# Dropping the filler products of TensorE in a two-layer decoder, all but the first 18

### Which function is being tuned?

```python
# layer 0
x = layernorm(x + causal_attention(x))          # 16 heads of 8, rope, rms norm of q and k
x = layernorm(x + cross_attention(x, ctx))      # 16 heads of 8
x = layernorm(x + bit_linear_ffn(x))            # ternary weights, depthwise conv of 3, 512 hidden
# layer 1
x = layernorm(x + window_and_latent_attention(x))   # window 32, 64 latents, two gates
x = layernorm(x + wide_attention_and_ff(x, ctx))    # 16 heads of 64, one shared K and V, gated ff
x = layernorm(x + shared_expert(x) + routed_expert(x))  # 8 experts, the best one taken
```

### What does the change do?

The table of places keeps only its first entry. Every keep_warm call looks its place up with a default of 0, so it issues nothing, and the wait in it is skipped as well.

```diff
-FILL = {
-    'start': 18, ('stacks', 0): 6, ('stacks', 1): 1, (0, 0, 0): 14, (0, 0, 1): 8, (0, 0, 5): 8,
-    ('ffn', 1): 6, ('ffn', 2): 24, ('window', 0): 8, ('to_wide', 0): 2, ('to_wide', 1): 30,
-    'sum5': 8, 'logits': 8, 'norm': 16,
-}
+FILL = {'start': 18}
```

### What did one profiled run look like?

The page is one execution under the profiler, slowest core; times in us unless marked ns, Lnnn a source line. Parts: engine busy times, 40 slices in busy tenths (PEclk is TensorE's granted clock), DMA queues, the critical chain, the costliest instruction groups (busy, mean ns, idle before and its releaser), DMA issues.

```text
span 197.9 us, 4272 instructions; the slowest of 8 cores (195.5 to 197.9 us)
## 1 busy us (share of the span) xinstructions
PE 176.8 (89%) x1653; PEld 120.5 (61%) x1653; DVE 138.5 (70%) x352; ACT 89.6 (45%) x183; POOL 83.2 (42%) x113
## 2 busy tenths in 40 slices
PE   6997879788989789999986769999999999999991
PEld 5576656445645569558864324544465669889991
DVE  7666656478878765977678849888898585626163
ACT  3075964515503732927344687677665600010000
POOL 8846626899212010000025279767878731000002
PEclk9999999999999966999999999999999999999999
DMA  5899996000000000000000000000000000000000
GB/s 96 224 226 298 372 315 244 11 0 3 3 0 0 0 2 3 0 0 3 3 3 0 0 0 0 3 0 2 2 3 0 0 3 0 0 3 0 0 0 27
DMA packets 2037, 9.15 MB, mean 46 GB/s; under 512 B 353, under 2 KB 866, under 8 KB 1762
## 3 DMA queue, kind: packets, MB, share of 16 engines
q1 hardware_dynamic: 2018, 8.89, 15.4%
HBM read 8.76 MB, written 0.13 MB: 45 GB/s over the span
## 4 chain that ended last, share of the span: by engine, by line
PE 70%; DVE 13%; ACT 7%; issue 3%; DMA 3%; POOL 2%; SPq 1%; POOLq 0%; DVEq 0%
PE PS L1028 7%; PE PS L912 7%; PE PS L902 4%; PE PS L505 3%; PE PS L465 3%; PE PS L903 3%; DMA R<-in_rows 3%; PE PS L609 3%; PE PS L1045 3%; PE PS L928 2%; PE PS L420 2%; DVE NMP L1586 2%; PE PS L514 2%; PE PS L409 2%; PE PS L436 2%
## 5 line engine op out<-in xcount | busy, mean ns | idle before, releaser
L1354 POOL TENSOR_TENSOR SM<-SM,powm 128x1 f32<-128x1 f32 (+2 forms) x12 | 7.3, 611 | 49.3 <-DVE SM L1527 49.3
L1996 DVE TENSOR_REDUCE NMW<-PS 128x1 f16<-128x512 f32 x32 | 20.7, 687 | 6.3 <-PE PS L884 5.7
L1293 ACT ACTIVATE AREA<-PS,LN_LIFT 128x512 f32<-128x512 f32 x32 | 20.3, 685 | 6.7 <-PE PS L903 3.7
L1494 POOL TENSOR_TENSOR VP<-VP,AREA 128x512 f32<-128x512 f32 x16 | 20.3, 1271 | 6.0 <-ACT AREA L1293 5.2
L1073 ACT ACTIVATE AREA<-PS,LN_LIFT 128x512 f32<-128x512 f32 (+1 forms) x24 | 14.6, 633 | 18.1 <-PE PS L469 10.9
L1586 DVE TENSOR_REDUCE NMP<-PS 128x4 f16<-128x512 f32 (+2 forms) x24 | 14.4, 625 | 4.7 <-PE PS L437 4.6
L912 PE MATMUL PS<-AREA,VX 128*64 128x256 f32 x128 | 15.5, 384 | 0.0
L1353 POOL TENSOR_TENSOR SM<-SM,powm 128x1 f32<-128x1 f32 x2 | 1.1, 548 | 32.8 <-DVE SM L1527 32.8
L2009 DVE RECIPROCAL V<-PS 128x256 f32<-128x256 f32 x8 | 14.1, 1758 | 1.1 <-PE PS L921 0.8
L1028 PE MATMUL PS<-AREA,W 128*128 128x256 f32 x64 | 14.3, 379 | 0.0
L902 PE MATMUL PS<-AREA,KHL 128*128 128x512 f16 x32 | 12.3, 385 | 2.1 <-ACT AREA L1286 2.1
(11 more groups left out here) (320 smaller groups left out, 423.0 us busy)
## 6 DMA issues: line engine op xcount, KB each, us to landing
W<-in_w SPq DMA_DIRECT2D x1, 3460.0 KB, 29.5
W<-in_w SPq DMA_DIRECT2D x1, 1888.0 KB, 18.4
AREA<-in_convrows SPq DMA_DIRECT2D x1, 768.0 KB, 12.8
AREA<-in_w SPq DMA_DIRECT2D x1, 512.0 KB, 8.3
R<-in_rows SPq DMA_DIRECT2D x1, 512.0 KB, 10.0
W<-in_w SPq DMA_DIRECT2D x1, 416.0 KB, 13.6
W<-in_w SPq DMA_DIRECT2D x1, 259.0 KB, 6.6
W<-in_w SPq DMA_DIRECT2D x1, 256.0 KB, 2.8
```

Source lines behind the costliest of these rows:

```text
L1293: f(PX[:, c % 2, kt, :], bank(3 + (NK * c + kt) % 2), ACT.Exp, scale=float(XD) ** -0.5, bias=LN_LIFT[:]).then_inc(*did("px"))
L1494: g_.tensor_tensor(XS[:, c % 2], XS[:, c % 2], PX[:, c % 2, kt], ALU.add).then_inc(*did("xadd" if kt == NK - 1 else None))
L1996: v.tensor_reduce(NMW[:, c, m:m + 1], bank(1 + n % 2 if n else 3), AX.X, ALU.max, negate=True).then_inc(*did("xmax"))
```

### How fast was the old version?

| | before |
|---|---|
| median of 3 runs | 199.24 us |
| the profiled execution's own time | 199.63 us |
| its span, slowest core (core 1) | 197.9 us |
| the other cores | 195.5 to 196.4 us |
| TensorE matmul busy | 176.8 us (89%) |
| VectorE, ScalarE, GpSimd busy | 138.5, 89.6, 83.2 us |
| share of the chain that ended last | PE 70%, DVE 13%, ACT 7% |
| line 420 (the identity products) on that chain | 2.4% |

### Did it help?

Change in run time: +3.2%.

The kernel takes 205.47 us (median of 4 runs, 205.28 to 205.88) beside 199.48 us before: ratio 1.032, 95% interval 1.028 to 1.036, slower. The ratio compares means and leaves out the one run of the kernel before at 201.6 us, which fell in a slower state, so it is a little above 205.47 / 199.48. Measured once more beside the kernel before on another occasion it was 205.2 against 198.5 us, the same ratio 1.032 (1.027 to 1.036).

A forecast was written before the change was run, and what follows sets the result against it. Where the change acts, the VectorE and ScalarE chain was taken as the bound, with TensorE bounding the stages behind. Sum: 199.2 - 1 (gain) + 5 (clock falls) = about 203.2 us, range 199.5 to 208.

The forecast's parts named there:

- The even split between "within 2%" and "slower": For the whole kernel's time, chance 0.47 of staying within 2%, 0.48 of slower by over 2%, 0.05 of faster by over 2%.
- about 1 us is gained, as the first scores start earlier: Before attention 0 the products delay the first scores; ScalarE's 0.94 us idle comes back, so the gain is about 1 us.
- the other large batches are hidden: Ahead of the wide attention, 30 products end when VectorE delivers its tile (105.31 us); other large batches likewise cost nothing.
- falls behind the thin stretches, three on the slowest core, one of which it had: TensorE thins at 13 to 22, 64 to 71, 102 to 108, 165 to 169 us; slowest core's clock falls in three.
- two to three more falls at about 2 us each, 5 us together: Extra clock falls on the slowest core, some cheaper where VectorE paces the stage; 5 us added in all.
- The price of one fall, up to 2.4 us: Core 1 had half clock for about 6.8 us from 71 us and took 2.4 us longer than full-clock core 0.
- the clock holds on the real work alone, as from 107 to 116 us: Rival: TensorE half idle kept its clock there, so no more falls, only the gain: 198.3 us; no chance of its own.

### Why the prediction held in its direction and size, and which of its steps missed

The main cause: without the products TensorE's granted clock falls to half behind three gaps, at the ffn (between 66 and 81 us), ahead of the wide attention (105 to 122 us) and around the router (170 to 177 us), and the stages that follow run longer by 3.1, 1.9 and 1.5 us in the mean of the cores. The kernel went from 199.48 to 205.47 us. Putting back the products of one of these places removed the fall of its own stage (for the wide attention on six of eight cores) and brought back that stage's time, while the others stayed within half a microsecond of their length: the 38 products at the ffn alone gave 201.8 us, the 32 ahead of the wide attention alone 204.2, the 32 around the router alone 203.8, and taking only those at the ffn out of the kernel before cost 3.5 us (202.0 beside 198.5).

- Forecast: 203.2 us, range 199.5 to 208, slower by over 2% at 0.48. Measured 205.47 us, within the range and 3.2% slower. The time lies 2.3 us above the forecast: in the mean of the cores the three falls cost 6.4 us where 5 were put in, and where a gain of 1 us was put in, the early stage lost 0.5 and the conv gained 0.3. The even split between "within 2%" and "slower" was too mild, as the steps below show.
- The step "about 1 us is gained, as the first scores start earlier" missed. ScalarE's wait before the first weights did shrink by 0.77 us, but the layer 0 attentions became 0.5 us longer in the mean. The kernel starts with TensorE at its lower clock. With the early products the cores left it between 16 and 20 us, without them only between 21 and 23.6: eight transposes at 19.7 us took 1.04 us on core 7 of the kernel after, where on core 1 before they took 0.61. The clock's row prints 1.00 throughout and was taken at its word. With the 37 early products put back alone the kernel took 205.1 us, no slower than without.
- The step "the other large batches are hidden" held nearly: six products ahead of the last conv taps had cost 0.3 us on every core (9.4 to 9.1 us). The others cost nothing there: where a core kept its clock, the window and latent attention took 28.15 us and the router 4.5 us with the products and without.
- The step "falls behind the thin stretches, three on the slowest core, one of which it had" was right in kind. Falls came at the three later stretches, on nearly every core; one core of eight escaped the router's. At the first stretch, 13 to 22 us, the clock did not fall, it had not yet risen.
- The term "two to three more falls at about 2 us each, 5 us together" was a little small. On the slowest core after, against a core that kept its clock before, 13.7 us at half clock around the ffn cost 4.8 us, 10.2 us at the wide attention 2.2 us, and 3.4 us at the router 1.2 us. The price of one fall, up to 2.4 us, had been taken from the whole spans of two cores. The stage in which core 1 fell had lost 2.9 us against core 0 (31.0 beside 28.15), which the spans hide because core 0 began its first transposes 1.2 us later. The falls lasted up to twice as long as the 6.8 us that was read from the one fall before. The same time at half speed costs less at the wide attention, where VectorE and ScalarE pace the first scores: TensorE waits there 1.0 us for the one and 1.3 us for the other.
- The strongest way to the other side, "the clock holds on the real work alone, as from 107 to 116 us", leaned on one core. On five of the other cores of the same execution it fell right there for about 3.4 us, products and all, and their stage took 18.1 instead of 16.8 us. One look at all cores would have taken weight from that rival.

With each of the four batches put back alone, the returns do not add up in the time of the kernel (5.2 of 6.7 us) and nearly do in the stage means (7.2 of 6.8, or 6.4 of 5.9 against a second profile of the kernel after). That fits the slowest core setting the time, though the single returns of the wide and the router batch (0.8 and 1.2 us) are of the size of the intervals: with only the wide batch back, the stage came back by 2.4 us in the mean but the kernel by about 1, because the two cores that lost most at the ffn ended last. How much a core's fall costs varies from core to core though all do the same work: within one execution of the kernel after the window attention took from 29.6 to 31.7 us. Why a given core falls longer stays open.

Not tried: whether fewer or smaller products would hold the clock as well, and whether more of them would spare the five cores their short fall at the wide attention.

### What carries over to other kernels?

Work that nobody reads can hold TensorE's clock through a short gap, and is nearly free where TensorE waits anyway: price its removal by the stage behind the gap, at half clock, and not by its own busy time. Read the granted clock of all cores before calling a gap safe, and check matmul durations against a later group of the same shape wherever the record stands at 1.00 from the start. With several cores, repairing a single fall gets back less than the mean says, since the core with the worst of the others still ends last.

### What did the runs show of the hardware?

- Gaps of 1.7 us (at 64.6 and 106.5 us on core 7 of the kernel after) were followed by falls, of 7 to 14 us in all on each core, though TensorE had no longer gap near them.
- A gap's length alone does not tell. Waits of 1.2 to 1.5 us at about 25 and 36 us, on every core, were followed by a fall on one core in eight profiles of eight cores; at the router waits of 0.5 to 0.7 us were followed by one on seven of eight cores.
- A fall can come with no long gap too: core 1 of the kernel before fell at 71 us with all products in place, no wait above 0.5 us in the 10 us ahead, and 2.45 of the last 3 us busy.
- Half clock is not half speed of the kernel: over the three stages of core 7 of the kernel after, 27.3 us at half clock cost 8.2 us, between 0.22 and 0.35 us for each. The one fall of core 1 before, 6.8 us long, cost 2.9 us, 0.42 for each.
- With all eight cores at dense work from 120 to 165 us the granted clock stayed at 1.00, in the kernel before and, once the fall at the wide attention was over, in the one after.
